# First feed-forward stage's results stored by SyncE into tile rows and gathered by batch; the second stage's row loads issued in one run; last score minima placed later

## What was changed

In the first half a tile's result goes from `f_ys` to the same rows of a second table, `yr_scratch`, by plain stores that SyncE issues (`results`), and the 25 indirect stores of `back` are left to the second half. GpSimd reads the results of each 128 tokens with one indirect load (`fetch`), at the row numbers in `posi`: two before the first layer norm's power, two more at step -1 of the second attention, and one at each of 12 later steps. The table is filled once with zeros (`clear`). In the second half, the loads of tiles 12 to 24 are issued together after the last row numbers are known, those of tiles 20 to 24 no longer wait for indirect stores, the input buffers are 13 and not 12, and GpSimd's hold before store 6 covers the loads of tiles 12 to 19 (before: 12 to 15). Three index parts stand one step or two earlier. At the last odd attention step the minima of the last unit (`S`) follow three more operations. The zero tile `padt` lies in the result buffers, so the first `Y` waits for the fills. Removed declarations and the renaming of semaphores are left out below.

```diff
@@ -55,7 +52,7 @@
 NY = 11
-NX = 12
+NX = 13
 NW, W_LEAD = 5, 3
 ROW = 258
@@ -78,12 +75,14 @@
 HOLD = LAST_POST["place"] - F0 - 1
 POST = {"a": 14, "b": 15, "c": 16, "lg": 16, "gate": 17, "d": 18, "place": 18}
-INDEX = {60: 1, 63: 4, 65: 5}
+INDEX = {60: 1, 65: 5}
 INDEX_TR = {60: 0, 62: 2}
-INDEX_LATE = {74: 6, 75: 7}
+INDEX_LATE = {73: 6, 74: 7}
 LAST_Y = (NF - 2, NF)
+
+FETCH = {-1: (2, 3)} | {8 * b - 11 + i: (2 * b + i,) for b in range(2, NB) for i in range(2)}
 WE = 512 + 128 + 4
@@ -156,7 +155,8 @@
     xs_dram = [nc.dram_tensor(f"xs_scratch{st}", (XROWS, ROW), F32).ap() for st in range(2)]
-    ys_dram = [nc.dram_tensor("ys_scratch", (NT * 128, 128), F32).ap(), t["out"].rearrange("b s d -> (b s) d")]
+    yr_dram = nc.dram_tensor("yr_scratch", (XROWS, 128), F32).ap()
+    out_rows = t["out"].rearrange("b s d -> (b s) d")
...
@@ -204,7 +203,8 @@
     bkd = sb("bkd", [128, 128])
     f_xs = sb("f_xs", [128, NX, ROW])
     f_ys = sb("f_ys", [128, NY, 128])
-    f_tok = sb("f_tok", [128, 2, NF], U32)
+    padt = f_ys[:, 0:3, :].rearrange("p a b -> p (a b)")[:, 0:ROW]
+    f_tok = sb("f_tok", [128, NF], U32)
     f_xt = [sb(f"f_xt{i}", [128, 512]) for i in range(2)]
     f_e = [sb(f"f_e{i}", [128, NE]) for i in range(7)]
     f_full, f_base, f_gap = sb("f_full", [128, 1]), sb("f_base", [128, NE + 1]), sb("f_gap", [128, NE])
...
@@ -354,14 +353,24 @@
                                            ALU.mult, ALU.mult)
             i.then_inc(p_nrm, 1)
+        def fetch(j):
+
+            if j in (0, 2):
+                for i in range(NY):
+                    pool.wait_ge(d_yr[i], 16 * len(range(i, F_MORE if j == 0 else NF, NY)))
+            pool.indirect_dma_start(
+                x[:, j, :], None, yr_dram, bass.IndirectOffsetOnAxis(ap=posi[:, j:j + 1].bitcast(U32), axis=0)
+            ).then_inc(d_yt[j // 2], 16)
+
         def back(n):
+
             if n == HOLD:
-                for g in range(GROUP_OF[F_EACH], GROUP_OF[F_EACH + 1] + 1):
+                for g in range(GROUP_OF[F_EACH], GROUP_OF[F_MORE]):
                     pool.wait_ge(d_xs[g], 16 * (GROUPS[g][1] - GROUPS[g][0]) * (st + 1))
             pool.wait_ge(v_fy, NF * st + n + 1)
             pool.indirect_dma_start(
-                ys_dram[st], bass.IndirectOffsetOnAxis(ap=f_tok[:, st, n:n + 1], axis=0),
+                out_rows, bass.IndirectOffsetOnAxis(ap=f_tok[:, n:n + 1], axis=0),
                 f_ys[:, n % NY, :], None, bounds_check=NT * 128 - 1, oob_is_err=False).then_inc(d_ys[n % NY], 16)
         def biases(u):
@@ -379,6 +388,9 @@
             if st == 0 and s in (1, 3, 5):
                 biases(s + 1)
             if (b := pre_at(s + 1 if st and s < 0 else s - 1, "a", st)) is not None and (b or s < 0):
+                if st and b == 0:
+                    fetch(0)
+                    fetch(1)
                 pool_pow(rstd, half[:, 0:2], v_var0, p_pow0, B0 + b + 1)
             if (b := at(s, 13)) is not None and b < NB - 1:
                 pool_pow(r2, half[:, 0:4], v_var1, p_pow1, B0 + b + 1)
@@ -400,8 +412,11 @@
                 to_send.extend((j, ROUTE_NO[b], b) for j in range(*ROUTED[b]))
                 while to_send and b >= NB - 2:
                     send()
-            if 0 <= n - 2 < NF:
+            if st and 0 <= n - 2 < NF:
                 back(n - 2)
+            if st:
+                for j in FETCH.get(s, ()):
+                    fetch(j)
         return step
@@ -1173,8 +1188,7 @@
             if st == 0:
                 dve.wait_ge(d_x[min(b, 2)], 16)
             else:
-                for j in range(2 * b, 2 * b + 2):
-                    dve.wait_ge(d_yt[BACK_OF[j]], 16)
+                dve.wait_ge(d_yt[b], 32)
             norm_a(x[:, 2 * b:2 * b + 2, :], stats, mv, rstd, v_var0)
         def pre_a2(b):
@@ -1385,12 +1399,14 @@
         def Y(n):
             dve.wait_ge(t_fy, NF * st + n + 1)
-            before = st * len(range(n % NY, NF, NY)) + n // NY
-            if before:
-                dve.wait_ge(d_ys[n % NY], 16 * before)
-            if n in FIRST_OF:
+            if n >= NY:
+                dve.wait_ge((d_yr, d_ys)[st][n % NY], 16 * (n // NY))
+            if st == 0 and n == 0:
+                dve.wait_ge(d_empty[1], FILLS)
+                dve.wait_ge(d_clear, FILLS)
+            if st and n in FIRST_OF:
                 a0, a1 = GROUPS[FIRST_OF[n]]
-                dve.tensor_copy(f_tok[:, st, a0:a1].rearrange("p (n a) -> p n a", a=1),
+                dve.tensor_copy(f_tok[:, a0:a1].rearrange("p (n a) -> p n a", a=1),
                                 f_xs[:, a0 % NX:a0 % NX + a1 - a0, 128:129].bitcast(U32))
             V(dve.tensor_tensor(f_ys[:, n % NY, :], y_bank(n)[:, 0:128], first_layer(n)[:, 512:640], ALU.add))
             dve.scalar_tensor_tensor(f_ys[:, n % NY, :], f_ys[:, n % NY, :], f_xs[:, n % NX, 129:130], f_xs[:, n % NX, 130:ROW],
@@ -1431,7 +1447,7 @@
                 products(3)
             if s == NU + 2:
                 weigh(s - 3)
-            if s % 2 == 0 and 6 <= s < LAST_KEEP:
+            if s % 2 == 0 and 6 <= s < LAST_KEEP and s != NU:
                 keep(s - 6)
             if (b := pre_at(s, "b", st)) is not None:
                 pre_b(b)
@@ -1443,7 +1459,7 @@
                 extra(s)
             if s < NU and (b := post_at(s, "a")) is not None:
                 post_a(b)
-            if 4 <= s < NU + 4 and s != NU:
+            if 4 <= s < NU + 4 and s not in (NU, NU + 1):
                 TR(s - 4)
             if s == NU + 3:
                 routes(s - 1)
@@ -1473,6 +1489,9 @@
                     weigh(s - 2)
                 if s == NU - 1:
                     TR(NU - 4)
+                    keep(NU - 6)
+                    TR(NU - 3)
+                    index(4)
                 S(s)
             if s % 2 and 3 <= s < NU and s not in (NU - 3, NU - 1):
                 weigh(s - 2)
@@ -1530,33 +1549,37 @@
         rows = xs_dram[st].rearrange("(k p) d -> p k d", p=128)
         for k, n in BLOCKS:
-            sp.dma_start(rows[:, k:k + n, :], padt[:, :].rearrange("p (k d) -> p k d", k=1).broadcast_to((128, n, ROW))
+            sp.dma_start(rows[:, k:k + n, :], padt.rearrange("p (k d) -> p k d", k=1).broadcast_to((128, n, ROW))
                          ).then_inc(d_empty[st], 16)
+    def clear():
+
+        rows = yr_dram.rearrange("(k p) d -> p k d", p=128)
+        for k, n in BLOCKS:
+            sp.dma_start(rows[:, k:k + n, :], padt[:, 0:128].rearrange("p (k d) -> p k d", k=1).broadcast_to((128, n, 128))
+                         ).then_inc(d_clear, 16)
+
+    row_of = {}
+
     def gather(st, c, places, *gs):
         sp.wait_ge(v_rowi, 3 * st + places)
-        rows = {g: load(mybir.EngineType.SP, f_ri, *GROUPS[g], XROWS - 128) for g in gs}
+        for g in gs:
+            row_of.update(zip(range(*GROUPS[g]), load(mybir.EngineType.SP, f_ri, *GROUPS[g], XROWS - 128)))
         sp.wait_ge(d_row[c], 16 * (CH[c][1] - CH[c][0]) * (st + 1))
         for g in gs:
             a0, a1 = GROUPS[g]
             for n in range(a0, a1):
                 if n >= NX:
                     sp.wait_ge(v_fy, NF * st + n - NX + 1)
-                if n >= F_MORE:
-
-                    m = HOLD + n - F_MORE
-                    sp.wait_ge(d_ys[m % NY], 16 * (st * len(range(m % NY, NF, NY)) + m // NY + 1))
-                sp.dma_start(f_xs[:, n % NX, :], xs_dram[st][bass.ds(rows[g][n - a0], 128), :]).then_inc(d_xs[g], 16)
-
-    def results(c):
-
-        for i in range(NY):
-            sp.wait_ge(d_ys[i], 16 * len(range(i, (F_MORE, NF)[c], NY)))
-        for g, (j0, j1) in enumerate(BACK):
-            if CH[c][0] <= j0 < CH[c][1]:
-                sp.dma_start(x[:, j0:j1, :], ysv[:, j0:j1, :]).then_inc(d_yt[g], 16)
+                sp.dma_start(f_xs[:, n % NX, :], xs_dram[st][bass.ds(row_of[n], 128), :]).then_inc(d_xs[g], 16)
+
+    def results(*ns):
+
+        for n in ns:
+            sp.wait_ge(v_fy, n + 1)
+            sp.dma_start(yr_dram[bass.ds(row_of[n], 128), :], f_ys[:, n % NY, :]).then_inc(d_yr[n % NY], 16)
     def sp_program():
         sp.dma_start(x[:, 0:2, :], xv[:, 0:2, :]).then_inc(d_x[0], 16)
@@ -1585,23 +1608,27 @@
             sp.dma_start(w1[:, e, 0:512], t["W1"][e]).then_inc(d_w, 16)
             sp.dma_start(w2[:, 4 * e:4 * e + 4, :], t["W2"][e].rearrange("(c p) d -> p c d", p=128)).then_inc(d_w, 16)
         fill(1)
+        clear()
         gather(0, 0, 1, 0, 1, 2)
         sp.wait_ge(t_pv, NU)
         sp.dma_start(bq[:, :], t["w_q"]).then_inc(d_bq, 16)
         sp.dma_start(bu[:, :], t["w_kv_up"]).then_inc(d_bu, 16)
         sp.dma_start(bkd[:, :], t["w_kv_down"]).then_inc(d_bkd, 16)
         sp.dma_start(bo[:, :, :], t["w_out_b"].rearrange("(c p) n -> p c n", p=128)).then_inc(d_bo, 16)
+        results(*range(5))
         gather(0, 1, 2, 3, 4, 5)
+        results(*range(5, 10))
         gather(0, 1, 3, 6, 7)
-        results(0)
-        results(1)
+        results(*range(10, F_MORE))
+
+        sp.wait_ge(d_yt[0], 32)
```

(22 more changed lines are left out.)

## What the kernel has to compute

```python
x = x + _L0_attn_a_ref(_layernorm(x), w_qkv, w_out, rel_bias)        # 8 batches x 256 tokens, 16 heads of 64
x = x + _L0_ffn_ref(_layernorm(x), Wr, br, ln_g, ln_b, W1, b1, W2, b2)
x = x + _L0_attn_b_ref(_layernorm(x), w_kv_down, w_kv_up, w_q, w_out)
x = x + _L0_ffn_ref(_layernorm(x), Wr, br, ln_g, ln_b, W1, b1, W2, b2)

def _L0_ffn_ref(x, Wr, br, ln_g, ln_b, W1, b1, W2, b2):
    ...
    gates = jnp.max(router_probs, axis=-1, keepdims=True)
    idx = jnp.argmax(router_probs, axis=-1)          # one of 8 experts for each token
    ...
    h = jnp.einsum('te,td,edf->tf', onehot, xn, W1) + b1[idx]
    h = jax.nn.relu(h)
    y = jnp.einsum('te,tf,efd->td', onehot, h, W2) + b2[idx]
    y = y * gates
    ...
```

## Baseline

| | |
|---|---|
| time, median of 3 runs | 681.84 us (681.44 to 682.63) |
| profiled execution, its own time | 684.41 us |
| profiled execution, its span | 683.0 us |
| mean granted TensorE clock, share of full speed | 0.988 |
| busy: TensorE matmul / VectorE / ScalarE / GpSimd | 652.3 / 478.4 / 533.3 / 364.8 us |
| TensorE busy in 300 to 325, 325 to 345, 345 to 365, 365 to 385 us | 25.00, 17.63, 15.04, 18.13 us |
| granted clock in the same four stretches | 1.00, 1.00, 0.78, 0.96 |
| TensorE busy in 640 to 660, 660 to 683 us | 16.00 of 20.00, 17.87 of 23.00 us |
| GpSimd's indirect stores of results, each half | 25, median 0.98 us each |
| SyncE's loads of a tile, from issue to landing | 50 of 129 KB, median 2.3 us |

### One profiled run, no edit

One profiled execution on the slowest core, in us unless ns is written; L12 is line 12 of the kernel. 1 busy time (PEld: TensorE's weight loads), 2 busy tenths in 40 slices (PEclk: granted clock), 3 DMA queues, 4 the chain that ended last, 5 costly groups with the idle time before them and its releaser, 6 DMA issues.

```text
span 683.0 us, 17774 instructions
## 1 busy us (share of the span) xinstructions
PE 652.3 (96%) x5406; PEld 551.3 (81%) x5406; DVE 478.4 (70%) x2155; ACT 533.3 (78%) x1776; POOL 364.8 (53%) x678
## 2 busy tenths in 40 slices
PE   6999999999999999989987999999999999989986
PEld 5788888878788888779886788888888888869976
DVE  4766767776777677978644767687778776897723
ACT  3997878887878889766643998898989898885553
POOL 4654545474557555626543455465745575553455
PEclk9999999999999999999989999999999999999999
DMA  9999999999000000134411000000000000021220
GB/s 268 286 308 288 264 260 310 303 295 239 2 9 17 9 1 17 34 92 163 129 46 35 2 2 1 2 2 9 17 11 1 10 24 3 17 84 47 81 84 13
DMA packets 67468, 64.65 MB, mean 95 GB/s; under 512 B 7793, under 2 KB 63998, under 8 KB 67120
## 3 DMA queue, kind: packets, MB, share of 16 engines
q1 hardware_dynamic: 62624, 56.41, 29.9%
q0 software_dynamic: 3136, 6.34, 2.7%
q10 hardware_dynamic: 1616, 0.79, 0.5%
HBM read 19.93 MB, written 44.75 MB: 95 GB/s over the span
## 4 chain that ended last, share of the span: by engine, by line
PE 84%; DVE 7%; issue 3%; ACT 2%; another core or an unknown queue 1%; POOL 1%; DMA 1%; SPq 0%; DVEq 0%; ACTq 0%; POOLq 0%
PE ps L470 16%; PE ps L618 14%; PE ps L581 14%; PE ps L465 10%; PE ps L466 8%; PE ps L467 8%; PE ps L739 6%; PE ps L723 6%; DVE ring L1222 2%; ACT ring L924 1%; PE ps L655 1%; DMA wkn<-in_w_qkv 1%; PE ps L673 1%; ACT f_ht L973 1%
## 5 line engine op out<-in xcount | busy, mean ns | idle before, releaser
L353 POOL TENSOR_SCALAR ring<-ring,rs 128x256 f32<-128x256 f32 (+1 forms) x500 | 218.1, 453 | 216.2 <-DVE rs L1233 215.7
L924 ACT ACTIVATE ring<-ring,mn 128x256 f32<-128x256 f32 (+1 forms) x512 | 243.2, 487 | 0.0
L470 PE MATMUL ps<-ident,ring 128*128 128x128 f32 x896 | 120.8, 274 | 2.0 <-POOL ring L353 1.5
L618 PE MATMUL ps<-pt,v 128*64 128x256 f32 (+1 forms) x1024 | 112.6, 362 | 3.7 <-DVE ol L1101 3.1
L581 PE MATMUL ps<-qk 64*128 64x256 f32 (+1 forms) x1024 | 115.2, 363 | 0.8 <-DVE mn L1222 0.6
L470 PEld LDWEIGHTS ps<-ident,ring 128*128 128x128 f32 x896 | 102.2, 142 | 8.0 <-POOL ring L353 2.5
L618 PEld LDWEIGHTS ps<-pt,v 128*64 128x64 f32 x1024 | 66.5, 138 | 48.1 <-issue 15.1
L924 ACT ACTIVATION_READ_ACCUMULATOR ring<-ring,mn 128x1 f32 x512 | 103.7, 202 | 0.0
L581 PEld LDWEIGHTS ps<-qk 64*128 64x128 f32 x1024 | 82.6, 186 | 18.7 <-issue 10.0
L892 ACT COPY qk<-ps 128x512 f32<-128x512 f32 x128 | 74.7, 584 | 24.6 <-PE ps L467 23.1
L1222 DVE CUSTOM_DVE_ANT_0 ring<-ps,cm 128x128 f32<-128x128 f32 (+1 forms) x256 | 74.0, 351 | 3.9 <-PE ps L581 3.6
(11 more groups left out here) (212 smaller groups left out, 1348.6 us busy)
## 6 DMA issues: line engine op xcount, KB each, us to landing
xs_scratch<-padt SPq DMA_DIRECT2D x16, 2064.0 KB, 22.0
f_xs<-xs_scratch SPq DMA_DIRECT2D x50, 129.0 KB, 2.3
w<-in_W SPq DMA_DIRECT2D x16, 256.0 KB, 6.0
xs_scratch<-padt SPq DMA_DIRECT2D x2, 1677.0 KB, 21.3
T<-in_bias SPq DMA_DIRECT2D x2, 512.0 KB, 8.1
T<-in_bias SPq DMA_DIRECT2D x1, 1024.0 KB, 10.9
bu<-in_w_kv_up SPq DMA_DIRECT2D x1, 1024.0 KB
row<-in_x SPq DMA_DIRECT2D x1, 768.0 KB, 12.8
```

The costliest lines, as they stand in the source:

```text
L353: i = pool.tensor_scalar(ring[:, hh, it, 0:w], ring[:, hh, it, 0:w], rs[:, q], 1.0, ALU.mult, ALU.mult)
L470: return pe.transpose(out, src, ident[:, :])
L618: i = pe.matmul(PO[64 * hh:64 * hh + 64, col + lo:col + 256], a_v[b % 2][:, jt, 128 * c + 64 * hh:128 * c + 64 * hh + 64], a_pt[(U0 + u) % ...
L924: i = act.activation(ring[:, hh, it, 0:w], ring[:, hh, it, 0:w], ACT.Exp, bias=mn[:, q], scale=-1.0, accum_out=sm[:, q])
```

## Forecast, written ahead of the run

TensorE is busy nearly everywhere, so time changes only at its pauses around the two expert stages. 681.84 - 3 (first-stage stores) + 1.5 (late fetches) + 0 (second stage) = 680.3 us, between 675.5 and 684.5.

## Measured

Slower: a run takes 0.64% more time than it did.

Slower. The changed kernel took 688.77 us (median of 42 runs, 685.02 to 692.73). The kernel before took 684.23 us beside it (median of 42 runs, 680.6 to 691.4; its three runs of the front table had 681.84). The ratio is 1.0064, 95% interval 1.005 to 1.0078: about 4.4 us more, outside the predicted range and on the other side.

What follows compares the result with a forecast made beforehand.

Steps and rivals of the forecast that it cites:

- The stores held up the first stage, so without them the pause goes: First expert stage: its unexplained 3.52 us pause comes from the indirect stores; taking them out gives back about 3 us.
- delayed transfers: First expert stage: transfers, perhaps of instructions, were read as held up behind the scattered indirect stores.
- The fetches for the second batch come 1.9 us late, which costs 1.5 us: Layer norm of batch 1: fetches 2 and 3 wait for tile 24, data come at 374.16 against 372.25; 1.5 us charged.
- The others fit in GpSimd's idle time: Second attention: the fetches other than 0 to 3 fit in GpSimd's idle time, with nothing charged for them.
- The second stage: 0: Second expert stage: loads of tiles 20 to 24 come earlier, the 3.96 us pause stays with the stores; net 0.
- about half a microsecond: Second expert stage: what the longer hold and the later minima were said to cost or give, entered as 0.
- The strongest way to a slower kernel that was named: First-stage pause stays, fetches 2 and 3 take a microsecond longer and all their 2.9 us lateness is lost: about 684.7 us.

## Review

### Why the prediction was wrong

The kernel was forecast 1.5 us faster and is about 4.4 us slower, with 0.64% (0.50% to 0.78%). **The main cause: two side effects of the change, both forecast to cost nothing, cost about 4.4 us each, and together more than the first stage wins.** With the twelve later fetches issued one or two steps earlier, and nothing else altered, the ratio to the kernel before fell from 1.0064 to 1.0000 (0.9975 to 1.0025). With only the second expert stage put back to its old order of loads and stores it fell from 1.0064 to 1.0001 (0.9971 to 1.0031). With both it fell to 0.9929 (0.9904 to 0.9953), 679.75 us against 685.22 us. So the first stage's part is worth about 5 us, and was more than paid away. The sum also started from 681.84 us, the median of three runs, where 42 runs of the kernel before gave 684.23 us; that shifts the forecast time, not its steps.

In what follows a gain or a loss in the trace is the time of one event in the changed kernel's trace less its time in the trace of the kernel before, unless another run is named.

- **"The stores held up the first stage, so without them the pause goes": it went, and the term was too small.** 3 us were given back; the traces show 6.8 us won between the results of tiles 6 and 24 of that stage, 4.2 us of them between tiles 14 and 16, where the 3.52 us pause lay. In that stage ScalarE waited 5.39 us for results of TensorE that were recorded as done; no engine has such a wait there in any of the seven traces whose first stage has no indirect stores. The rest is not taken apart; a part of the gain goes with the clock: in the kernel before TensorE was granted a mean of 0.78 of full speed between 345 and 365 us, behind the pause, and 0.91 in the changed kernel. That the stores, and not something that came with them, made the pause is argued from these traces; no run took them out alone, and the loads of tiles 20 to 24 no longer wait for stores in that stage either. Why stores should hold anything up, for which the forecast offered delayed transfers, stays open.
- **"The fetches for the second batch come 1.9 us late, which costs 1.5 us": the lateness was right, the price was not.** VectorE waited 2.08 us for that fetch. Yet from the last result of the first stage to the eighth step of the second attention the gain only went from -7.50 to -7.38 us. This step failed in pricing a wait in a pipeline that is still filling at nearly its length; here about 0.1 us of 2.08 us reached that eighth step. The lateness came out right partly by luck, as its terms were off in opposite directions: SyncE's store of a tile landed in 1.5 us (median), and not in the 2.47 us of an indirect store, while a fetch took 2.7 us (median).
- **"The others fit in GpSimd's idle time": this is one of the two steps that failed.** GpSimd's longest idle stretch in a batch of eight steps, 5.3 us, would hold two fetches, but it lies in front of step 5, and the fetches stood at steps 5 and 6, behind it. There a fetch of 1.09 us follows the 1.02 us power of the layer norm, the next weighing of scores starts late, and TensorE's transposes wait for GpSimd. It cost 4.6 us in the trace from step 8 to step 48, some 0.9 us in each of five batches; the first two of the twelve, in a batch where no such power stands in front, cost nothing (-7.50 us at the last result, -7.38 us at step 8). With both fetches of a batch at step 4, the same twelve fetches cost nothing between steps 8 and 48 (-5.57 to -5.54 us in that run's trace), and GpSimd was busy as long as in the changed kernel (100.77 and 99.94 us of 160).
- **"The second stage: 0": this is the other, wrong by 5.5 us in the trace.** Two parts of the change push the stage's held stores back. SyncE loads the row numbers of all 13 remaining tiles, from 641.32 to 643.36 us, after the last of them is known and before it issues the first of their loads, which so starts 3.9 us behind the last scatter of rows (639.60 to 643.50); before, eight of the numbers were in registers when the rows landed, and it was 1.9 us (642.67 to 644.57). With these loads in two calls again, and nothing else altered, the ratio was 1.0033 (1.0007 to 1.0058). And the hold covers twice as many loads, so the first held store starts 7.5 us behind the first load and not 4.5 us. The run of stores, and with it the moment at which TensorE goes on, move back: from 17.3 us behind the result of tile 6 before to 23.9 us, and it was 17.4 us with the old order. In the traces the loads in two calls alone took 2.0 us off these 23.9 us, and the hold as short as before, alone, 4.5 us. How the loss of time divides between the two is open all the same: with the short hold alone the ratio has an interval from 0.9993 to 1.006, and behind tile 6 the two traces lose 1.7 and 2.8 us. The forecast had noticed the longer hold, and given it, with the later minima, "about half a microsecond".
- **The strongest way to a slower kernel that was named did not happen**: the pause went, and the late fetches cost next to nothing. The kernel became slower by two terms that had been set to zero.

### What to carry to other kernels

Busy share does not tell whether a piece of work fits on an engine: look at where in the period the idle time lies, and what stands behind the place where the work is put. One or two steps of 64 earlier, the same fetches were free. When a transfer waits for several values, issue what is ready first: one run of loads that begins by reading every register gives its first load the latest start, and a hold that covers more loads hands that lateness on. And measure the parts of a change one by one: here a gain of 0.7% was hidden in a change that was 0.64% slower.

### What was not expected of the hardware

Every stage here in which GpSimd sends results back with indirect stores, nine of them in the eight traces, has a pause at a run of such stores (six to ten, most of them 1.28 us apart): VectorE, ScalarE or both wait for results of TensorE that its own rows show as ended long before. The ends of matmuls are modelled in the profile, so it may also be that TensorE ran them later than its rows say. In the changed kernel TensorE's matmuls for tile 13 are recorded from 654.42 to 655.48 us:

```profile
654.32 0.97 PEld L754 LDWEIGHTS ps<-w,f_ht 128*128 128x128 f32 x8
654.42 1.06 PE L754 MATMUL ps<-w,f_ht 128*128 128x128 f32 x8
...
661.07 0.17 DVE L1409 COPY f_tok<-f_xs 128x3 uint32<-128x3 uint32 x1 [6.50 <-remote]
...
661.16 1.14 ACT L988 ACTIVATE f_ht<-ps,w 128x128 f32<-128x128 f32 x4 [1.82 <-remote]
```

VectorE goes on with that tile at 661.07 and ScalarE at 661.16, 1.5 us after the last store of the run had ended at 659.61. In the kernel before, VectorE went on 1.25 us after such a run (656.51 and 657.76), and ScalarE in the first stage 1.04 us after one (344.53 and 345.57); with the second stage put back to its old order it was 1.26 us for ScalarE (654.83 and 656.09). With the later fetches moved to step 4, though, VectorE went on 0.14 us after the run (659.81 and 659.95) and ScalarE only 2.33 us after it, and with the hold as short as before VectorE went on once at 657.58, in the middle of a run that ended at 660.45, so the distance is no fixed one. With the fetches moved and the second stage in its old order a second, shorter pause follows a run of four stores (660.20 to 665.21): ScalarE waits 1.80 us there, up to 666.01. What holds the results back is not shown by any run.

The Trainium skill, "SBUF — State Buffer", section "SBUF: two separate sides", says that on the engines' side only the port pair that VectorE and GpSimd share causes contention, and that TensorE and ScalarE never wait on anyone. The rows show no wait at such a port, so they neither bear this out nor speak against it; but a lock between VectorE and GpSimd alone does not account for the pause, as TensorE's results reach ScalarE late too (it goes on at 661.16, 1.82 us idle).
